# Removing the waited memsets behind indirect scatters and in the expert steps of an eight-layer graph and expert network

**Profile.** The page is one execution under the profiler, slowest core; times in us unless marked ns, Lnnn a source line. Parts: engine busy times, 40 slices in busy tenths (PEclk is TensorE's granted clock), DMA queues, the critical chain, the costliest instruction groups (busy, mean ns, idle before and its releaser), DMA issues.

```text
span 4927.7 us, 75534 instructions
## 1 busy us (share of the span) xinstructions
PE 3735.8 (76%) x19152; PEld 2468.1 (50%) x19152; DVE 3216.6 (65%) x8314; ACT 2672.8 (54%) x8902; POOL 2811.3 (57%) x3741
## 2 busy tenths in 40 slices
PE   6878999644279999969577777778999956666564
PEld 2346666443134444558345555545656545555453
DVE  9976777442459999875668888743333446666743
ACT  6855777412168888844247777643233335665321
POOL 4667777777778888517247777530000057777064
PEclk9989999757589999989789899889999967777698
DMA  3023333443223333422446666610000033434424
GB/s 130 22 63 93 92 92 92 62 103 94 61 68 93 91 92 91 63 84 80 128 137 179 178 178 179 157 49 1 13 13 7 11 90 104 105 102 100 86 69 133
DMA packets 278831, 441.45 MB, mean 90 GB/s; under 512 B 114083, under 2 KB 192782, under 8 KB 278158
## 3 DMA queue, kind: packets, MB, share of 16 engines
q0 software_dynamic: 124624, 331.70, 26.8%
q1 hardware_dynamic: 147230, 98.37, 7.0%
q10 hardware_dynamic: 6560, 6.55, 0.4%
HBM read 368.84 MB, written 67.60 MB: 89 GB/s over the span
## 4 chain that ended last, share of the span: by engine, by line
PE 36%; POOL 23%; issue 16%; DVE 16%; DMA 4%; ACT 4%; DVEq 1%; POOLq 0%; SPq 0%; ACTq 0%
POOL bigt L1030 7%; PE PB L2011 7%; PE PB L3159 7%; POOL bigt L2659 5%; PE PB L3143 4%; POOL RECS L365 4%; POOL iotai L346 3%; PE PB L2021 2%; PE PB L2541 2%; PE PB L734 2%; DMA bigt<-YTAB,bigt 2%; DVE XNT L2934 1%; POOL OUTS L1716 1%; ACT XNT L2625 1%; PE PB L2033 1%
## 5 line engine op out<-in xcount | busy, mean ns | idle before, releaser
L2541 PE MATMUL PB<-XNT 128*128 128x260 f32 x1760 | 582.9, 468 | 24.2 <-DVE bigt L2513 20.4
L1983 POOL DMA_INDIRECT bigt<-YTAB,bigt x440 | 481.7, 1095 | 119.4 <-issue 118.6
L2659 POOL DMA_INDIRECT bigt<-ZTAB,DO x440 | 447.2, 1016 | 168.0 <-issue 120.9
L1030 POOL DMA_INDIRECT bigt<-HTAB,bigt x440 | 423.8, 963 | 157.8 <-issue 89.5
L365 POOL DMA_INDIRECT RECS<-bigt x391 | 390.5, 999 | 190.5 <-DVE bigt L713 109.5
L725 ACT ACTIVATE bigt<-bigt 128x128 f16<-128x128 f16 x1214 | 373.9, 388 | 141.2 <-DVE bigt L698 141.2
L2625 ACT ACTIVATE XNT<-bigt 128x65 f32<-128x65 f32 x1768 | 446.2, 336 | 0.0
L2541 PEld LDWEIGHTS PB<-XNT 128*128 128x128 f32 x1760 | 361.6, 227 | 82.6 <-DVE XNT L2421 24.7
L2659 POOL DMA_INDIRECT bigt<-KVTAB,DO x296 | 295.2, 997 | 186.5 <-DMA KVTAB<-bigt 83.0
L2011 PE MATMUL PB<-bigt 128*128 128x512 f32 x880 | 397.3, 593 | 3.0 <-DVE bigt L2199 3.0
L734 PE MATMUL PB<-bigt 128*128 128x440 f16 x1564 | 352.2, 354 | 28.0 <-ACT bigt L725 20.4
(11 more groups left out here) (491 smaller groups left out, 9673.3 us busy)
## 6 DMA issues: line engine op xcount, KB each, us to landing
bigt<-YTAB,bigt POOLq DMA_INDIRECT x552
bigt<-SRT SPq DMA_DIRECT2D x56, 128.0 KB, 2.7
OUTS<-bigt SPq DMA_DIRECT2D x56, 128.0 KB, 2.2
SRT<-bigt SPq DMA_DIRECT2D x11, 640.0 KB, 9.9
bigt<-HTAB,bigt POOLq DMA_INDIRECT x440, 2.8
bigt<-ZTAB,DO POOLq DMA_INDIRECT x440, 2.8
KVTAB<-bigt SPq DMA_DIRECT2D x25, 258.0 KB, 2.4
YTAB<-bigt SPq DMA_DIRECT2D x10, 640.0 KB, 10.5
```

What stands on the lines that cost most here:

```text
L1030: e.indirect_dma_start(out=Gt[:, g % GB, j, :], out_offset=None, in_=HTAB, in_offset=bass.IndirectOffsetOnAxis(ap=SO[:, g * G + j:g * G + ...
L1983: e.indirect_dma_start(out=Gt[:, g % GB, j, :], out_offset=None, in_=YTAB, in_offset=bass.IndirectOffsetOnAxis(ap=SO[:, g * G + j:g * G + ...
L2541: m = e.matmul(self.PV[n % len(self.PV)], self.OH[:, g % self.MB, j, :], self.msg[:, g % self.MB, j, :], start=(k == 0), stop=(k == self.H ...
L2659: e.indirect_dma_start(out=dst[:, j, :], out_offset=None, in_=table, in_offset=bass.IndirectOffsetOnAxis(ap=DO[:, g * G + j:g * G + j + 1] ...
```

**Starting point.**

- time, median of 3: 4936.28 us (4931.73 to 4936.33)
- span of the profiled execution: 4927.7 us
- busy: TensorE / VectorE / ScalarE / GpSimd: 3735.8 / 3216.6 / 2672.8 / 2811.3 us
- memsets of `rest` (L346): 1100, 218.8 us busy
- TensorE busy, 1175 to 1260 us: 2.55 us
- TensorE's wait for GpSimd at L2039, 1280 to 1385 us: 46.8 us
- experts of the second block, 2200 to 2385 us: TensorE / GpSimd busy: 170.69 / 132.72 us
- experts of the fourth block, 4700 to 4890 us: TensorE / GpSimd busy: 138.82 / 134.17 us
- indirect gathers, mean: first layer L1030 / second graph layer L1983: 963 / 1095 ns

**Task.**

```python
x = x + _L0_gnn_ref(_layernorm(x), edge_index, W, a)              # gathers h[dst]
x = x + _L0_ffn_ref(_layernorm(x)[None], ...)[0]                  # 32 experts, top 1
x = x + _L1_gnn_ref(_layernorm(x), edge_attr_8, edge_attr_4, ...) # gathers ys[dst], yv[dst]; uses the attributes
x = x + _L1_ffn_ref(_layernorm(x)[None], ...)[0]                  # 6 experts, top 2
x = x + _L2_gnn_ref(_layernorm(x), src, dst, ...)                 # gathers K[src], V[src]
x = x + _L2_ffn_ref(_layernorm(x)[None], ...)[0]                  # every expert on every row
x = x + _L3_gnn_ref(_layernorm(x), W, att, src, dst)              # gathers z[src]
x = x + _L3_ffn_ref(_layernorm(x)[None], ...)[0]                  # 8 experts, top 2
```

**Change tried.** Three calls of `rest` go: behind every second record scatter, in every step of the `direct` expert loop, and behind every second row scatter of the first expert layer. The rests in the gather loops of the first graph layer (`pool_edges`) and of the third (`gather_rows` with `run=3`) stay.

```diff
@@ attr_scatters
                     in_=ATTR[:, piece % 2, k, :], in_offset=None).then_inc(recs_out[piece % 2].sem, 16)
-                if n > 1 and c % 2:
-                    rest(e)
                 recs_next[0] = c + 1
@@ routed, pool(e), row scatters
                         in_=xs[:, t, :], in_offset=None).then_inc(rows_out.sem, 16)
-                    if t % 2:
-                        rest(e)
                 attr_scatters(e, 116)
```

**Outcome.** The edit saved 2.1% of the run time.

The changed kernel took 4832.09 us, median of 4 (4820.61 to 4833.81), against 4936.06 us before: ratio 0.9785, 95% interval 0.9774 to 0.9797. The forecast was 4869 us with a range of 4850 to 4905: the direction was right, the gain of 104 us was larger than the 67 us forecast. "Second" and "fourth block" mean the second expert layer (6 experts) and the fourth (8 experts).

A forecast was written before the change was run, and what follows sets the result against it. The prediction took GpSimd's queue to set the pace around the change. Gains of 42 us (scatters), 27 us (last block) and 4 us (second block) made 73 us, less 6 us for longer transfers: 4869 us, range 4850 to 4905.

The forecast's parts named there:

- Scatters around the first expert layer: Row and record scatters, 1035 to 1380 us: about 102 rests on GpSimd's chain at 0.41 us each, 42 us gained.
- The 30 rests before that stretch: Rests before 1035 us: claimed to be off the path, so no gain was counted for them.
- the last 65 scatters: The last 65 record scatters of the first expert layer's stretch: 32 or 33 of the about 102 rests on the chain.
- Second block's experts: Expert steps of the second block: TensorE busy 171 of 185 us, so removing the rests there gains 4 us.
- Fourth block's experts: Expert steps of the last block: about 40 us leave GpSimd's 190 us, counted as 27 us for TensorE's own small gaps.
- Longer transfers without pauses: Transfers following each other without a pause take longer: 6 us taken off the gain, from gathers of 1095 against 963 ns.
- The way to end slower: Without rests each of some 430 scatters and gathers takes 0.5 us more: 140 us of loss, 5005 us; chance of slower 0.05.

**Why the prediction had the direction right and the size wrong.**

**The main cause of the gain.** GpSimd issues its transfers one by one, and in three stretches its queue set the pace: the scatters around the first expert layer (340.0 us before, 294.0 after), and the expert steps of the second (173.8 to 151.0 us) and fourth block (180.4 to 148.0 us). Together 101.2 us, less 5.6 us lost elsewhere, make the 95.6 us between the profiled spans. With the rests put back in the steps alone the kernel took 4883.5 us; put back behind the scatters alone, 4873.6 us; the changed kernel took 4832.1 us. Each restored its own stretches to the old length and left the others short.

**Scatters around the first expert layer: right, slightly small.** The prediction took 102 rests on the path at 0.41 us each, 42 us. The count was right: 204 memsets stood in that stretch. A rest was worth 0.45 us in the mean. The memsets and the waits for them held 76.5 us, and ordinary issue gaps, which had been 39.7 us, came back at 70.1 us; the difference of 46.1 us is the stage's gain. One pair of transfers had been read where a mean over the stretch was to be had. Four fifths of the rests there cost 0.41 to 0.44 us, and some 20 of them more, up to 0.9 us; the wait behind one was 0.28 us for 95 of the 102. The 30 rests before that stretch were rightly taken as off the path: without them the first row scatter started at 1040.2 us, with them at 1039.3 us, as both times it waited for VectorE (13.9 and 5.7 us). TensorE still waits for GpSimd at the end of the second graph layer's preparation, 32.8 us against 46.8 us before. These 14 us are about what the 32 or 33 rests among the last 65 scatters were worth.

**Second block's experts: this is the step that failed.** The prediction gave the removal of the rests there 4 us, because TensorE was busy 171 of 185 us, and took that as near the floor of the stage. It was 22.8 us, and with the rests put back there alone the stage went from 151.0 to 175.1 us. TensorE's busy time was no floor. A step took 3.22 us before (173.8 us over 54 intervals), close to the 3.26 us of GpSimd's two transfers, gaps and rest; after it, 2.80 us, which is TensorE's own pace: it was busy 150.2 of 151.0 us and held 97.5% of the chain of waits. Two things were wrong in the 4 us. The busy share itself left 14 us (185 less 171), and the prediction gave no reason for counting only 4 of them. And in the stretches from first to last result scatter matmul busy time fell from 159.7 to 150.2 us with the instructions and the granted clock (1.00) unchanged, so 9.5 us of it had been slack counted as work. The weight loads were a truer gauge, 144.4 us before and 143.4 us after: they showed room for up to 30 us in 174 us, of which 23 us were gained.
The Trainium skill, in Perfetto Trace Analysis, section Identifying the Most-Contended Engine, says that matmul busy share is a poor measure of a kernel's distance from its limit, and that the share of peak arithmetic reached and the busy share of weight loads should be used. On the busy shares these rows agree: 92% for the matmuls and 83% for the loads in the old stretch. The reason that the page gives, that pipelined instructions look smaller in the trace, is not what erred here: the matmuls' busy time looked larger than the work needed, 159.7 against 150.2 us.
The chain of waits over this stretch in the kernel before pointed the right way: 68% on GpSimd and issue gaps, 22% on TensorE. The prediction argued from the chain for the scatters, but from the busy share for this stage.

**Fourth block's experts: right mechanism, a little small.** 27 us were forecast, 32.4 us came. The sum had been 40 us on GpSimd's side, of which 13 us were taken off for gaps of TensorE's own. TensorE's gaps were mostly waits for gathered rows, 30.7 us before and 7.4 us after in its transposes, and so were for the most part a consequence of GpSimd's pace, not a cost of their own. What did stand in the way was small: GpSimd waited 14.2 us for VectorE's results after the change, 2.5 us before.

**Longer transfers without pauses: no such cost.** 6 us were taken off the gain for transfers that would take longer without a pause before them. The mean of a record scatter was 999 ns before and 995 ns after; in the stretch of 181 scatters it was 971 and 970 ns. In the second block the mean result scatter did grow, from 1033 to 1087 ns, but the gathers beside it shrank from 993 to 963 ns. Both together took 103.5 us before and 105.0 us after, in a stage where GpSimd then waited 33.7 us for VectorE's results anyway; in the fourth block they took 107.0 and 107.4 us. Why those scatters grew stays open. The way to end slower, by which each of some 430 transfers would grow by 0.5 us, did not come about; it was also priced wrongly. 215 us less the gain of 73 us are indeed about 140 us of loss, but that is 5078 us and not 5005 us, the figure that comes out when the loss is added to 4863 us, a time that already holds the gain. The 1095 ns of the second graph layer's gathers, which had suggested longer transfers, belongs to that stage: it is 1086 ns after, and there was no rest among those gathers in either kernel.

**The sum.** Against the forecast gain of 67 us the stages gave 4 us more in the scatters, 19 us more in the second block, 5 us more in the fourth, and 6 us for the pause that was not needed; 5.6 us went elsewhere. The largest part is 3.5 us between the second block's steps and the fourth graph layer's gathers (1605.7 and 1609.2 us). That stretch took 1602.0 to 1607.8 us in the four kernels with rests put back, which share its code, so 3.5 us is no more than its spread.

**What to carry to other kernels.**

Before a busy share is taken as the floor of a stage, read the chain of waits over just that stage, and compare the step's length with the sum of what each engine does in one step: the engine whose sum it matches sets it. The same matmuls cover more busy time when waits break them up (159.7 against 150.2 us here); use the weight loads' time or an undisturbed step. A small instruction that an in-order queue waits for costs its own time and both waits less the gap it hides, and costs almost nothing once another engine is slower: a rest in every fourth step added 0.9 us where one in every step added 24 us.

**What the runs showed of the hardware.**

An indirect transfer of 128 rows mostly held GpSimd for 0.95 to 1.0 us, with a gap of 0.30 us behind it, whether it scattered or gathered. Two waited memsets of 0.2 us between two of them mostly added 0.42 us between record scatters, where the wait behind the second was 0.28 us, and 0.69 us in the expert steps, where it was 0.54 us. Their removal left the record scatters' durations as they were (971 and 970 ns for 181 of them), which had not been expected. The result scatters of the second block grew from a median of 1005 to 1103 ns without rests, and were 1096 ns in the run that put rests back behind the row and record scatters alone; those of the fourth block stayed (1005 and 996 ns).
